# Expert results are added straight into the output tensor instead of into two partial sums that a last stage joins

**Profile.** How to read it: one execution, slowest core, us unless ns; L and a number is a source line. 1 busy time by engine, 2 the same in 40 slices (tenths; PEclk the granted TensorE clock), 3 DMA queues, 4 the chain that set the end, 5 groups by cost and what they waited for, 6 DMA issues and landing times.

```text
span 1104.1 us, 20877 instructions
## 1 busy us (share of the span) xinstructions
PE 928.2 (84%) x5544; PEld 821.1 (74%) x5545; DVE 683.6 (62%) x1621; ACT 483.6 (44%) x1023; POOL 608.7 (55%) x480
## 2 busy tenths in 40 slices
PE   3189989989989989989989997719999999999930
PEld 2168768768768768768768875619999999999930
DVE  4764874874874974964965864865555555555523
ACT  3443523524524524434434432445555555555520
POOL 4044337637637637538538545645776777767740
PEclk9689999999989989989989997959999999999975
DMA  7200012012012012012012005485777777777769
GB/s 293 88 1 1 20 39 76 30 38 80 24 38 86 19 38 86 19 38 86 21 36 86 20 30 197 159 272 110 132 133 122 132 125 128 132 120 131 115 137 362
DMA packets 73297, 104.82 MB, mean 95 GB/s; under 512 B 8336, under 2 KB 61712, under 8 KB 72752
## 3 DMA queue, kind: packets, MB, share of 16 engines
q0 software_dynamic: 26928, 37.90, 19.2%
q1 hardware_dynamic: 45184, 62.31, 17.6%
q10 hardware_dynamic: 1152, 4.19, 0.9%
HBM read 49.05 MB, written 55.31 MB: 95 GB/s over the span
## 4 chain that ended last, share of the span: by engine, by line
PE 35%; issue 27%; POOL 23%; DMA 6%; DVE 5%; ACT 2%; SPq 1%; POOLq 0%; DVEq 0%; ACTq 0%
PE ring L476 20%; PE scr L476 9%; POOL hid_lo L1318 9%; POOL listed L1373 8%; POOL res L1366 4%; PE ring L626 3%; PE ring L644 3%; DMA part<-sum_b 2%; DMA sum_a<-ysb,put_now 1%; DMA eraw<-w_down 1%; DMA wraw<-w 1%; DVE wlo L1034 1%; POOL sc L1343 1%; SPq L465 1%; POOL sc L1353 1%
## 5 line engine op out<-in xcount | busy, mean ns | idle before, releaser
L1318 POOL TENSOR_TENSOR hid_lo<-hid,hid_hi 128x512 fp32r<-128x512 f32 x112 | 159.9, 1436 | 207.6 <-ACT hid_hi L728 207.2
L1385 POOL DMA_INDIRECT sum_a<-ysb,put_now x72 | 111.7, 1552 | 77.8 <-ACT ysb L854 66.0
L476 PE MATMUL ring<-y_hi,whi 128*128 128x512 f32 x256 | 110.0, 430 | 50.2 <-DVE hid L957 25.5
L1373 POOL DMA_INDIRECT listed<-xrow,slot_u x128 | 129.9, 1015 | 37.1 <-issue 37.1
L476 PE MATMUL ring<-feat_hi,whi 128*128 128x512 f32 x288 | 117.9, 409 | 17.6 <-DVE hid L957 15.1
L1385 POOL DMA_INDIRECT sum_b<-ysb,put_now x72 | 111.8, 1552 | 33.4 <-DMA sum_b<-ysb,put_now 18.5
L476 PE MATMUL ring<-whi,hid_hi 128*128 128x256 f32 x448 | 127.6, 285 | 1.4 <-POOL hid_lo L1318 1.4
L476 PE MATMUL ring<-wlo,hid_hi 128*128 128x256 f32 x448 | 126.7, 283 | 0.0
L476 PE MATMUL ring<-whi,hid_lo 128*128 128x256 f32 x448 | 126.7, 283 | 0.0
L735 ACT ACTIVATE gate<-ring 128x512 f32<-128x512 f32 x112 | 66.2, 597 | 127.8 <-PE ring L476 127.7
L728 ACT CAST hid_hi<-hid 128x512 fp32r<-128x512 f32 x112 | 68.9, 617 | 108.0 <-DVE hid L957 107.8
(11 more groups left out here) (203 smaller groups left out, 2360.7 us busy)
## 6 DMA issues: line engine op xcount, KB each, us to landing
xg<-listed SPq DMA_DIRECT2D x144, 144.0 KB, 2.8
eraw<-w_up SPq DMA_DIRECT2D x16, 352.0 KB, 6.9
xin<-x SPq DMA_DIRECT2D x8, 512.0 KB, 3.5
sum_b<-padrow SPq DMA_DIRECT2D x8, 512.0 KB, 3.8
sum_a<-x SPq DMA_DIRECT2D x8, 512.0 KB, 3.0
part<-sum_a SPq DMA_DIRECT2D x8, 512.0 KB, 12.4
part<-sum_b SPq DMA_DIRECT2D x8, 512.0 KB, 14.0
out<-part ACTq DMA_DIRECT2D x8, 512.0 KB, 6.7
```

What stands on the lines that cost most here:

```text
L476: mm = pe.matmul(out, lhs[a], rhs[b], start=first and n == 0, stop=last and n == 2)
L1318: G.tensor_tensor(hid_lo[:, f, :], hid[:, silu.events[turn.kind].index(event) % 2, :], hid_hi[:, f, :].bitcast(F32), ALU.subtract).then_in ...
L1373: G.indirect_dma_start(out=listed, out_offset=bass.IndirectOffsetOnAxis(ap=slot_u[:, i:i + 1], axis=0), in_=xrow[:, i // TOPK, :], in_offs ...
L1385: G.indirect_dma_start(out=sums[j % SUMS], out_offset=bass.IndirectOffsetOnAxis(ap=put_now[:, at:at + 1], axis=0), in_=ysb[:, j, :], in_of ...
```

**Starting point.**

- time, median of 3 runs: 1101.08 us (1095.45 to 1102.24)
- the profiled execution: 1106.28 us, span 1104.1 us
- TensorE busy over the span: 928.2 us (84%)
- GpSimd busy over the span: 608.7 us (55%)
- indirect stores to `sum_a`, to `sum_b`: 72 and 72, 1552 ns each
- first and last store to `sum_a` begin: 751.5 us, 1062.7 us
- loads of the join from `sum_a`, `sum_b`, median to landing: 12.4 us, 14.0 us, 8 of 512 KB each

**Task.**

```python
x = x + attn(layernorm(x))                       # 4096 tokens of 256 features, gated-sum mixer and SwiGLU
# and then the mixture of experts, E = 16 experts, K = 4 of them for each token
xn = layernorm(x)
probs = softmax(xn @ gate_w.T)
topk_w, topk_idx = top_k(probs, K); topk_w /= topk_w.sum(-1)
combine = (one_hot(topk_idx, E) * topk_w[..., None]).sum(1)
shared = silu_mul(xn @ shared_gate_up.T, SI) @ shared_down.T * sigmoid(xn @ shared_gate_vec.T)
for w_gu, w_d, cw in experts:                    # 2 * 176 hidden columns each
    sparse += silu_mul(xn @ w_gu.T, I) @ w_d.T * cw[:, None]
out = x + shared + sparse
```

**Change tried.** Both sums and the join are gone. The dense result is stored in `out`, and every expert tile is added to `out`; ids from 4096 on are dropped by a bounds check. The test for a change of expert now compares a tile with the one right before it. Where they differ, the tile waits for the DMAs of the three tiles before it (the fourth before it has landed already, since its buffer is used again); where they don't, the same three waits ask only for the round before. The kernel's last wait is for the dense stores, behind the one for all expert stores.

```diff
--- before.py
+++ after.py
@@ -53,9 +53,7 @@
 XW = 288
 WCOL, IDCOL = D, D + E
 LISTED = E * SPAN + E * P
-SUMS = 2
 PICKED = TOKENS * TOPK
-JOIN = 8
 GROUP = 4
 GROUPS = LISTS // GROUP
 EU = KD * 2 * EI
@@ -65,7 +63,7 @@
 RUNS, PEEL = 8, 2
 AHEAD = 11
 SPLIT_FIRST = 12
-TABLES_SET, LISTS_SET = 10, 22
+TABLES_SET, LISTS_SET = 10, 21
 assert (GROUPS - 2 * PEEL) % RUNS == 0
 assert LISTS % GROUP == 0
 KINDS = ["pre", "first", "steady", "tail", "last"]
@@ -139,7 +137,6 @@
 
 def build(nc, x, w1, w_up, w_down, out, xn2_rows, acc, ids, picked):
     listed = nc.dram_tensor("listed", (LISTED, XW), F32, kind="Internal").ap()
-    sum_a, sum_b = sums = [nc.dram_tensor(f"sum_{n}", (TOKENS + P, D), F32, kind="Internal").ap() for n in "ab"]
     ctx = ExitStack()
     with ctx:
         def sb(name, shape, dt, where=ctx):
@@ -248,9 +245,6 @@
         ysb = sb("ysb", [P, GROUP, D], F32, moe)
         put_now = sb("put_now", [P, 2 * GROUP], U32, moe)
         moe.close()
-        join = ExitStack()
-        part = sb("part", [P, SUMS, JOIN, TOKENS // JOIN // P * D], F32, join)
-        join.close()
 
         ring = ctx.enter_context(nc.psum_tensor("ring", [P, PAIRS, 2, CHUNK], F32))
         scr = ctx.enter_context(nc.psum_tensor("scr", [P, 2, CHUNK], F32))
@@ -289,7 +283,6 @@
 
         x_in = sem("x_in")
         acc_out = sem("acc_out")
-        zero_out = sem("zero_out")
         pad_out = sem("pad_out")
 
         id_out = sem("id_out")
@@ -318,10 +311,7 @@
         ht_lo_done = [sem(f"ht_lo_done{j}") for j in range(GROUP)]
         y_done = [sem(f"y_done{j}") for j in range(GROUP)]
 
-        part_in = [sem(f"part_in{i}") for i in range(JOIN)]
-        o_out = sem("o_out")
         put_set = [sem(f"put_set{j}") for j in range(GROUP)]
-        summed = sem("summed")
         vconsts = sem("vconsts")
 
         def whi_c(c0, n):
@@ -332,7 +322,7 @@
 
         def scattered(chunks):
 
-            return chunks * (16 * TT * TOPK) + 16
+            return chunks * (16 * TT * TOPK)
 
         def slot_of(turn, event):
 
@@ -411,7 +401,7 @@
                 def store_acc():
 
                     sp.wait_ge(*pair_done.at(turn, "D1"))
-                    sp.dma_start(sum_a[bass.ds((c - 1) * CHUNK, CHUNK), :].rearrange("(t p) d -> p t d", p=P),
+                    sp.dma_start(out[bass.ds((c - 1) * CHUNK, CHUNK), :].rearrange("(t p) d -> p t d", p=P),
                                  x1[:, :, :]).then_inc(acc_out, 16)
                 if turn.kind == "last":
 
@@ -431,11 +421,7 @@
                     expert_weights(range(EARLY + 3, E))
                 elif turn.shared:
                     store_acc()
-                if turn.front:
-                    sp.dma_start(sum_b[bass.ds(c * CHUNK, CHUNK), :].rearrange("(t p) d -> p t d", p=P),
-                                 padrow[:, 0:D].unsqueeze(1).to_broadcast([P, TT, D])).then_inc(zero_out, 16)
                 if turn.kind == "first":
-                    sp.dma_start(sum_a[TOKENS:TOKENS + P, :], padrow[:, 0:D]).then_inc(zero_out, 16)
                     sp.dma_start(listed[E * SPAN:LISTED, :].rearrange("(e p) d -> p e d", p=P),
                                  padrow[:, :].unsqueeze(1).to_broadcast([P, E, XW])).then_inc(pad_out, 16)
             sp.wait_ge(consts, 1)
@@ -460,11 +446,7 @@
 
             for j in range(GROUP):
                 sp.wait_ge(sent[j], 16 * GROUPS)
-            for i in range(JOIN):
-                for n, s in enumerate(sums):
-                    sp.dma_start(part[:, n, i, :], s[0:TOKENS, :].rearrange("(p i n) d -> i p (n d)", p=P, i=JOIN)[i]
-                                 ).then_inc(part_in[i], 16)
-            sp.wait_ge(o_out, 16 * JOIN)
+            sp.wait_ge(acc_out, 16 * CHUNKS)
 
 
         @block.tensor
@@ -880,10 +862,6 @@
                 take_result(GROUPS - 1, j)
 
 
-            for i in range(JOIN):
-                act.wait_ge(summed, i + 1)
-                act.dma_start(out.rearrange("(p i n) d -> i p (n d)", p=P, i=JOIN)[i], part[:, 0, i, :]).then_inc(o_out, 16)
-
 
         @block.vector
         def _(dve):
@@ -944,10 +922,6 @@
 
                 i = silu.events[turn.kind].index(event)
                 dve.wait_ge(*silu.at(turn, event))
-                if turn.kind == "first" and not i:
-
-                    dve.wait_ge(id_out, scattered(0))
-
                 if i >= 2:
                     was = silu.events[turn.kind][i - 2]
                     dve.wait_ge(*hid_top.at(turn, was))
@@ -1079,9 +1053,8 @@
                 dve.wait_ge(lists_t, 1)
                 note(V.tensor_copy(of_list[:, :, :, :].rearrange("o w h p -> o (w h p)"), scr[0:1, 0, :]))
                 flat = of_list[:, 0, :, :].rearrange("o h p -> o (h p)")
-                note(V.memset(other[:, 0:4], 1.0))
-                note(V.tensor_tensor(other[:, 4:LISTS + 2], flat[:, 2:LISTS], flat[:, 0:LISTS - 2], ALU.not_equal))
-                note(V.scalar_tensor_tensor(other[:, 2:LISTS + 2], flat[:, 0:LISTS], float(E), other[:, 2:LISTS + 2], ALU.is_ge, ALU.max))
+                note(V.memset(other[:, 0:3], 1.0))
+                note(V.tensor_tensor(other[:, 3:LISTS + 2], flat[:, 1:LISTS], flat[:, 0:LISTS - 1], ALU.not_equal))
                 note(V.tensor_scalar(flat, flat, float(E - 1), None, ALU.min))
                 of4 = of_list[:, 0, :, :].rearrange("o h p -> o (h p)")[:, 0:LISTS].rearrange("o (g j) -> o g j", j=GROUP)
                 note(V.scalar_tensor_tensor(packed[:, :], of4[:, :, 3], float(E), of4[:, :, 2], ALU.mult, ALU.add))
@@ -1269,10 +1242,6 @@
                                         ).then_inc(ht_lo_done[j], 1)
             groups(dve, group)
 
-            for i in range(JOIN):
-                dve.wait_ge(part_in[i], 16 * SUMS)
-                V.tensor_tensor(part[:, 0, i, :], part[:, 0, i, :], part[:, 1, i, :], ALU.add).then_inc(summed, 1)
-
 
         @block.gpsimd
         def _(pool):
@@ -1308,7 +1277,6 @@
             G.affine_select(out=earlier[:, :], in_=earlier[:, :], compare_op=ALU.is_gt, fill=0.0, base=0,
                             pattern=[[1, P]], channel_multiplier=-1).then_inc(consts, 1)
 
-            pool.dma_start(sums[1][TOKENS:TOKENS + P, :], padrow[:, 0:D]).then_inc(id_out, 16)
             pool.wait_ge(vconsts, 1)
 
             def turn_(turn):
@@ -1377,14 +1345,17 @@
 
             def send(g, at, j, differ):
 
-                free = tile_done(sent, g, j, SUMS)
-                if differ is not None:
-                    back = g if j >= SUMS else g - 1
-                    free = (free[0], (differ // 2 ** ((j + GROUP // 2) % GROUP)) % 2 + back)
-                apart(pool, tile_done(put_set, g, j), tile_done(y_done, g, j), *([(free[0], free[1] * 16)] if free else []))
-                G.indirect_dma_start(out=sums[j % SUMS],
-                                     out_offset=bass.IndirectOffsetOnAxis(ap=put_now[:, at:at + 1], axis=0),
-                                     in_=ysb[:, j, :], in_offset=None, compute_op=ALU.add).then_inc(sent[j], 16)
+                change = 1 if differ is None else (differ // 2 ** ((j + GROUP // 2) % GROUP)) % 2
+                rivals = []
+                for back in (1, 2, 3):
+                    was = (j - back) % GROUP
+                    done = (g if back <= j else g - 1) + change
+                    if not isinstance(done, int) or done > 0:
+                        rivals.append((sent[was], done * 16))
+                apart(pool, tile_done(put_set, g, j), tile_done(y_done, g, j), *rivals)
+                G.indirect_dma_start(out=out, out_offset=bass.IndirectOffsetOnAxis(ap=put_now[:, at:at + 1], axis=0),
+                                     in_=ysb[:, j, :], in_offset=None, compute_op=ALU.add, bounds_check=TOKENS - 1,
+                                     oob_is_err=False).then_inc(sent[j], 16)
 
             def group(g, odd, half):
                 differ = None if isinstance(g, int) else pool.value_load(others[0:1, bass.ds(g, 1)], min_val=0, max_val=15)
@@ -1394,7 +1365,6 @@
 
             pool.wait_ge(lists, LISTS_SET)
             pool.wait_ge(acc_out, 16 * CHUNKS)
-            pool.wait_ge(zero_out, 16 * (CHUNKS + 1))
             G.memset(ht_hi[64:EHP, :, :].bitcast(F32), 0.0).then_inc(pad_rows, 1)
             G.memset(ht_lo[64:EHP, :, :].bitcast(F32), 0.0).then_inc(pad_rows, 1)
             groups(pool, group)
```

**Predicted.** TensorE was taken to set the pace of the expert tiles, 2.13 us each. From 1101 us, minus 34 for the join, plus 15 for changes of expert and 3 for wider gaps, gave 1085 us, range 1066 to 1112 us.

**After the run.** New time over old: 1.0124, so slower.

Over four runs each, side by side, the changed kernel took 1111.72 us (1110.13 to 1113.67) and the old one 1098.26 us (1094.02 to 1102.24): the ratio is 1.0124, with an interval from 1.0083 to 1.0165. The change made the kernel 1.2% slower, where 1085 us had been forecast. The execution profiled before the change took 1106.28 us, longer than any of these four of the old kernel; so the two spans differ by 4.6 us only, and the medians by 13.5 us.

What follows compares the result with a forecast made beforehand.

Steps and rivals of the forecast that it cites:

- about 15 waits: Expert stage: sixteen experts make about 15 places where a store waits for its neighbour, 5.2 us from start to start, not 1.85.
- The join: After the last expert store: only 16 loads, 8 additions and 8 stores run there, so removing them saves about 34 us.
- True changes of expert: Expert stage: GpSimd needs 20.0 us per expert against TensorE's 19.2 us, about 1 us an expert, 15 us in all.
- Longer gaps by more computed waits: Between expert stores: three computed waits instead of one may widen the 0.30 us gap; 3 us put in.
- the strongest way to a slower kernel: Expert stores: waits and bounds check lengthen each by 0.3 us, giving about 1120 us; slower by over 1% had 0.18.
- Slower adds to a single tensor: Expert stores: adds slowed by one tensor and a bounds check; raised only after the measurement, with no chance given.

**Why the prediction was wrong.**

**The main cause.** The change made the kernel slower because 13 tiles at both ends of the expert stage now wait for the landing of the store right before them, though they need not. These tiles lie in the unrolled groups, the first two and the last two of the 36 groups of four, which are written out ahead of the loop and behind it. Tiles 1, 2, 3 and 5 have the same expert as the tile before, and tiles 135 to 143 are empty. With these 13 waits removed, and nothing else, the kernel took 1082.82 us, 0.983 of the old kernel's time on the same chip; with them it had taken 1.012 of it. In the traces the 144 stores take 355.9 us from first to last with them and 328.6 us without: 27.4 us, or 2.1 us for each wait. The whole balance of the traces is 34.9 us gained at the join, 27.4 us lost in these waits and 15.4 us lost at the true changes of expert.

**The step that failed: about 15 waits.** The prediction priced about 15 places where a store waits for its neighbour, the changes of expert, and no others. It passed over `change = 1 if differ is None`: the unrolled groups don't look up whether the expert changed (`differ` is the register that would tell), and every tile there counts as a change. The old kernel had that branch too, but it asked for the store two before, which lay mostly landed when the next pair came; its stores 133 to 143 took 23.1 us for ten. The same branch on the store one before took 39.3 us. The missing 13 waits measured 27.4 us, and 1085 us plus 27.4 us is close to the 1111.72 us measured. That the rest fits so well is partly luck: the forecast began 3 us above the old median of 1098.26 us and had 3 us for longer gaps that did not come, and against that stand some 6 us that no term explains (below). It is luck too that the time still lies inside the stated 1066 to 1112 us: that range had no room set aside for this mechanism.

**The join: right.** About 34 us were forecast. In the traces the time from the last store to the end fell from 39.4 to 4.5 us, by 34.9 us. With the join left out and the old waits kept the kernel went from 1102.33 to 1064.93 us, by 37.4 us.

**True changes of expert: right in size, in part by luck.** The forecast was 15 us, as GpSimd would need 20.0 us for an expert of 9 tiles and TensorE 19.2 us. From store 5 to store 133, with 14 changes, the old kernel took 277.2 us and the changed one 292.6 us, 15.4 us more; with the needless waits gone it is still 293.6 us. A change costs 1.1 us on average, less than the 3.3 us that its gap grows, because behind it GpSimd runs 1.85 us a store until it has caught up. But the experts aren't all of 9 tiles, and the cost falls on the short ones: two of six tiles in a row (78 to 89) took 25.8 us in the old kernel and 30.0 us in the changed one, while the one of 19 tiles (19 to 37) took 41.9 and 40.5 us. The delay reaches the engines ahead through the four result buffers: with only the true waits left, ScalarE waited 27.9 us in 23 waits for a landing that freed its buffer, and 3.1 us in 3 waits in the old kernel.

The forecast also had no term for TensorE's clock. Behind the two short experts the changed kernel shows these rows (by stretch: busy time of TensorE, its weight loads, VectorE, ScalarE, GpSimd, then granted clock, DMA share, GB/s; then the store of tile 98):

```profile
970.00:975.00 5.00, 3.77 (x26) 3.18 (x25) 1.46 (x7) 1.82 (x7) 4.32 (x3) 1.00 0.84 135
975.00:980.00 5.00, 4.40 (x21) 4.05 (x22) 2.24 (x8) 2.15 (x8) 4.16 (x3) 0.60 0.72 103
980.00:985.00 5.00, 5.00 (x29) 5.00 (x29) 1.94 (x7) 1.69 (x6) 2.06 (x2) 0.72 0.79 116
985.62 1.55 POOL L1356 DMA_INDIRECT out<-ysb,put_now  x1 [3.25 <-issue]
```

TensorE had stood idle for 1.2 of 5 us, then the granted clock was 0.60 and 0.72 over two stretches of 5 us, a mixture of its two levels (0.5 is 1.2 GHz, 1.00 is 2.4 GHz). The old kernel had 1.00 from 750 to 1050 us. Store 98 came 4.8 us after the one before, with no change of expert there (2.3 us in the old kernel). So up to 2.5 us of the 15.4 us may be the clock's and not GpSimd's; that is an estimate from these two gaps, and no run holds the two apart.

**Longer gaps by more computed waits: wrong, but small.** 3 us had been put in, and the strongest way to a slower kernel (about 1120 us) was that every store takes 0.3 us longer through the waits and the bounds check. The gap between stores that wait for nothing stayed at 0.30 us and the store at 1.55 us. Time was lost on the slow side that the prediction feared, but by another mechanism.

**Slower adds to a single tensor: not so.** This was a rival tested afterwards, and not one of the prediction's. The old kernel with only its waits exchanged, and still with two sums and the join, took 1149.83 us against 1102.33 us. So the waits cost 47.5 us by themselves; its stores 5 to 133 took 291.2 us, and 292.6 us with all adds in one tensor. With the even tiles' adds going to the output under a bounds check, but with the old waits, they took 277.6 us, and 277.2 us in the old kernel.

**What stays open.** The old median of 1098.26 us plus 42.8 us of longer stores less 34.9 us is 1106 us, 5.6 us below the median measured. The first store began anywhere from 742.5 to 751.5 us in the six traces, latest in the two with the old waits, but one trace of each kernel can't tell whether that is more than scatter; and the interval of the ratio is about 4.5 us to each side; the rest was not looked into.

The Trainium skill, on the page "DMA: Bandwidth & Descriptors", section "Anatomy of one DMA — SWDGE (gpsimd) path", puts the fixed cost of a DMA from GpSimd at about 2.0 us, most of it the receipt of the last write. The trace agrees in size only: a store that writes no row at all mostly has 2.7 us from its start to its landing, but 1.55 us of them are spent on GpSimd and 1.15 us behind it; with rows to add (128 KB) it has 3.7 to 3.8 us, 2.1 to 2.3 us of them behind GpSimd. How much of that is the receipt, no row here shows. The same page, section "Rules for kernel authors", says that an accumulating DMA and any other access to the same bytes must be kept apart by the earlier one's semaphore. That is why the waits at true changes can't be dropped; no run here dropped them.

**What to carry to other kernels.**

When a change alters what a wait asks for, count the places where it applies in all versions of the loop's body, the unrolled first and last rounds too. A conservative constant that was free while it asked for an event long past (the store two before) is dear as soon as it asks for the last one: here 13 such waits gave back 27 of the 35 us that the join had cost. A quick view for it is the starts of one repeated instruction, subtracted from each other, along the whole stage: the ends stood out with 4.7 and 3.7 us, one gap after another, where the loop had such a gap, but for one, only at a change of expert and 1.86 us behind it. And price a stall by the length of each stretch, not by the mean: short experts paid here, the longest didn't.

**What the runs showed of the hardware that was not expected.**

- A scatter whose rows are all dropped by the bounds check still takes 1.55 us on GpSimd, and mostly lands 2.7 us after its start (one took 3.70 us); with rows to add, the stores at the start of the stage landed after 3.7 to 3.8 us.
- Three computed waits instead of one add nothing between two stores that wait for nothing: the gap stays at 0.30 us. Behind a wait that really blocks, the next store starts 1.0 us after the landing, of which about 0.72 us comes after the last wait.
- The granted clock fell behind stalls of TensorE: in the expert stage of the changed kernel the granted clock showed 0.60 and 0.72 in two stretches of 5 us, partly its lower level (1.2 GHz), after 5 us in which TensorE was busy for 3.77 us. The traces of all four kernels with the new waits have such a fall, less deep in some, between 955 and 985 us; the two with the old waits had 1.00 from 750 to 1050 us.
